# Finer waits for the first batch's stacks, another order of the first work, and the layer norm's pieces at slots 6 to 8

## What was changed

Three things change.

1. **Stacks by groups.** The DMAs of the first batch's stacks count on four new semaphores, one for each group of four heads, nine DMAs each; TensorE waits for one group ahead of heads 0, 4, 8 and 12 of that batch. All other batches count as before.
2. **Order at the start.** SyncE issues the load of `x_new` of batch 1 ahead of the 24 late constants (it then waits there until batch 0 is normalised). GpSimd prepares k and q of batch 0 before it waits for the late constants and takes the power for `guide_norms`. VectorE takes the values' two turns of batch 0 before it waits for the late constants and makes the products of `guide_products`.
3. **Tables.** Statistics piece 2 goes from behind (7, 0) to behind (6, 3), piece 3 from (7, 1) to (7, 0), the aggregation from (7, 2) to (7, 1). The four normalised tiles go from (8, 1), (8, 2), (8, 3), (9, 0) to (8, 0), (8, 1), (8, 2), (8, 3).

```diff
-NXT_STATS_AT = {(6, 0): 0, (6, 2): 1, (7, 0): 2, (7, 1): 3, (7, 2): T}
-NXT_NORMALISE_AT = {(8, 1): 0, (8, 2): 1, (8, 3): 2, (9, 0): 3}
+NXT_STATS_AT = {(6, 0): 0, (6, 2): 1, (6, 3): 2, (7, 0): 3, (7, 1): T}
+NXT_NORMALISE_AT = {(8, t): t for t in range(T)}
...
-        q_in = by_parity("q_in", nexts, 6 * NG * 16)
-        k_in = by_parity("k_in", nexts, 3 * NG * 16)
+        first_in = [sem(f"first_stacks_in{g}") for g in range(NG)]
+        FIRST_IN = (6 + 3) * 16
+        next_stacks = (nexts[0], lambda s: [(0, ())] if s else [])
+        q_in = by_parity("q_in", next_stacks, 6 * NG * 16)
+        k_in = by_parity("k_in", next_stacks, 3 * NG * 16)
...
-                                 ).then_inc(k_in[B.n % 2].sem, 16)
+                                 ).then_inc(first_in[g] if B.first else k_in[B.n % 2].sem, 16)
...
-                                 ).then_inc(q_in[B.n % 2].sem, 16)
+                                 ).then_inc(first_in[g] if B.first else q_in[B.n % 2].sem, 16)
...
             def first(B):
                 if B.s == 0:
-                    load_x(B + 1)
                     for side in "kq":
                         store_parts(B, OWN, side)
...
                 sp.dma_start(dst, src).then_inc(early_in, 16)
+            load_x(Batch(0, 1))
             for dst, src in loads:
...
                     deviation(B, OWN)
                     deviation(B + 1, OWN)
+                    for side in "kq":
+                        prepare(B, OWN, side)
                     rest_in(pool)
                     pool.wait_ge(g_step, 2)
                     nc.gpsimd.tensor_tensor(guide_norms[:, 0, :], guide_norms[:, 1, :], minus_half[:, 0:H],
                                             ALU.pow).then_inc(g_step, 1)
-                    for side in "kq":
-                        prepare(B, OWN, side)
                     deviation(B + 2, OWN)
...
                     layer_norm(B, OWN)
                     layer_norm(B + 1, OWN)
+                    take_turn(B, "v", 0)
+                    take_turn(B, "v", 1)
                     rest_in(dve)
                     guide_products()
-                    take_turn(B, "v", 0)
-                    take_turn(B, "v", 1)
                     layer_norm(B + 2, OWN)
...
             def max_tiles(B, h, tiles):
...
-                if h == 0 and 0 in tiles:
+                if B.first and h % G == 0 and 0 in tiles:
+                    pe.wait_ge(first_in[h // G], FIRST_IN)
+                elif h == 0 and 0 in tiles:
```

## What the kernel has to compute

```python
x = x + attn_a(layernorm(x), Wq, bq, Wk, bk, Wv, bv, Wo, bo)   # causal mask
x = x + ffn(layernorm(x), g_info, W_qkv, W_proj, b_proj)       # two classes of positions
x = x + attn_b(layernorm(x), Wqkv, Wo)                          # rotary q and k
x = x + ffn(layernorm(x), g_info, W_qkv, W_proj, b_proj)

# inside each block, per sequence and head
scores = einsum('qd,kd->qk', q, k) * scale   (+ mask)
out    = softmax(scores) @ v                  -> all heads together @ Wo + bo
```

## The kernel as it stood

| | us |
|---|---|
| runs before, device time | 4595.83 (median of 3), 4589.55 to 4609.39 |
| profiled execution, device time | 4589.67 |
| its span, first to last instruction | 4587.8 |
| TensorE busy in it | 4295.0 |
| VectorE busy | 3130.3 |
| ScalarE busy | 2505.1 |
| GpSimd busy | 1657.8 |

### One profiled run, no edit

How to read it: one execution, slowest core, us unless ns; L and a number is a source line. 1 busy time by engine, 2 the same in 40 slices (tenths; PEclk the granted TensorE clock), 3 DMA queues, 4 the chain that set the end, 5 groups by cost and what they waited for, 6 DMA issues and landing times.

```text
span 4587.8 us, 70665 instructions
## 1 busy us (share of the span) xinstructions
PE 4295.0 (94%) x26116; PEld 1911.1 (42%) x26116; DVE 3130.3 (68%) x6572; ACT 2505.1 (55%) x3362; POOL 1657.8 (36%) x922
## 2 busy tenths in 40 slices
PE   5999999999889999999999999999999699999999
PEld 2555555555423433343443333333333233333333
DVE  3655656555376777677777776777766388888886
ACT  2555555555445555555555566566666266666665
POOL 3356565554513443535445243343343300000000
PEclk8999999999989999999999999999999799999999
DMA  5454454544332434343343443443443233333331
GB/s 155 135 174 140 153 163 135 178 142 131 110 96 80 127 99 120 90 124 107 103 123 104 123 129 91 127 120 96 132 113 102 87 85 92 89 94 92 91 93 39
DMA packets 302610, 525.56 MB, mean 115 GB/s; under 512 B 58360, under 2 KB 236476, under 8 KB 285884
## 3 DMA queue, kind: packets, MB, share of 16 engines
q1 hardware_dynamic: 259772, 485.39, 36.6%
q10 hardware_dynamic: 42496, 35.66, 2.4%
HBM read 317.30 MB, written 201.46 MB: 113 GB/s over the span
## 4 chain that ended last, share of the span: by engine, by line
PE 77%; DVE 17%; issue 3%; POOL 1%; DMA 1%; SPq 1%; ACT 1%; DVEq 0%; POOLq 0%
PE o_ps L1266 18%; PE scores L1227 17%; DVE neg_max L898 12%; PE scores_t L1245 11%; PE turn_ps L1298 10%; PE turn_ps L1272 6%; PE turn_ps L1352 5%; PE turn_ps L1305 5%; PE turn_ps L1310 1%; DVE xn L866 1%; PE scores L1230 1%; PE scores_t L1248 1%; PE turn_ps L1316 1%; DVE shift_parts L908 1%; DVE bn L848 1%
## 5 line engine op out<-in xcount | busy, mean ns | idle before, releaser
L898 DVE TENSOR_REDUCE neg_max<-scores 128x1 f32<-128x512 f32 (+3 forms) x4096 | 2454.4, 634 | 1113.2 <-PE scores L1227 679.6
L1096 ACT ACTIVATE probs<-scores_t 128x1024 f32<-128x1024 f32 (+2 forms) x2048 | 1850.9, 943 | 1106.6 <-PE scores_t L1245 870.9
L1227 PE MATMUL scores<-k_stack,q_stack 98*128 98x512 bf16 (+4 forms) x4096 | 1287.5, 369 | 108.1 <-DVE neg_max L898 48.6
L1245 PE MATMUL scores_t<-q_stack,k_stack 100*128 100x512 bf16 (+3 forms) x4096 | 1028.7, 362 | 3.3 <-DMA q_stack<-shift_rows 2.7
L1266 PE MATMUL o_ps<-probs,values 128*32 128x512 f32 (+1 forms) x8192 | 1012.4, 565 | 0.1
L1227 PEld LDWEIGHTS scores<-k_stack,q_stack 96*128 96x128 bf16 (+1 forms) x4096 | 360.4, 97 | 1306.9 <-DVE neg_max L898 993.3
L1245 PEld LDWEIGHTS scores_t<-q_stack,k_stack 100*128 100x128 bf16 x4096 | 393.7, 98 | 447.5 <-issue 119.0
L750 POOL TENSOR_TENSOR parts<-qk_f,parts 128x1024 bf16<-128x1024 f32 x128 | 273.1, 2133 | 487.8 <-ACT parts L1142 464.2
L770 POOL TENSOR_TENSOR sim_inv<-sim_parts,minus_half 128x64 f32<-128x64 f32 x32 | 337.7, 10552 | 197.1 <-DVE sim_parts L979 197.1
L763 POOL TENSOR_TENSOR x_res<-x_res,o_bias_s 128x1024 f32<-128x1024 f32 x32 | 75.6, 2364 | 915.1 <-DMA x_res<-x_after 915.1
L718 POOL TENSOR_SCALAR var_eps<-mean_var 128x4 f32<-128x4 f32 x64 | 14.7, 230 | 963.4 <-DVE mean_var L855 963.4
(11 more groups left out here) (113 smaller groups left out, 4095.1 us busy)
## 6 DMA issues: line engine op xcount, KB each, us to landing
q_stack<-q_parts SPq DMA_DIRECT2D x1536, 64.0 KB, 2.7
values<-v_stage SPq DMA_DIRECT2D x64, 1024.0 KB, 4.0
values<-values SPq DMA_DIRECT2D x64, 1024.0 KB, 6.2
k_parts<-parts SPq DMA_DIRECT2D x192, 256.0 KB, 2.7
q_parts<-parts SPq DMA_DIRECT2D x192, 256.0 KB, 4.4
k_stack<-k_parts SPq DMA_DIRECT2D x256, 192.0 KB, 3.2
k_stack<-k_parts SPq DMA_DIRECT2D x256, 128.0 KB, 3.2
x_after<-x_res ACTq DMA_DIRECT2D x48, 512.0 KB, 2.9
```

Source lines behind the costliest of these rows:

```text
L898: nc.vector.tensor_reduce(neg_max[:, h % G, t:t + 1], bank[:, 0:n], AX.X, ALU.max, negate=True).then_inc(max_done.sem, 1)
L1096: nc.scalar.activation(probs[c][:, h % G, 0:n], st[i][:, 0:n], ACT.Exp).then_inc(exp_done.sem, 1)
L1227: last = nc.tensor.matmul(bank[:, 0:n], q[0:r, h, t * P:(t + 1) * P], k[0:r, h, 0:n], start=True, stop=kind != CAUSAL)
L1245: last = nc.tensor.matmul(st[i][:, off:off + L - q0], k[0:ROWS, h, kt * P:(kt + 1) * P], q[0:ROWS, h, q0:L], start=True, stop=kind != CAUSAL)
```

## Expected

TensorE (77% busy) sets the pace, with VectorE counting where TensorE waits. Start 13.2 + first stage 4.5 + second 9.0 + third 19.2 = 45.9 off the profiled 4589.67 gives 4543.8; forecast 4545 us, range 4526 to 4566.

## Timing with the edit

Change in run time: -1.0%.

The changed kernel takes **4553.16 us** (median of 4, 4540.22 to 4567.15) against 4597.68 (median of 4) for the kernel before: the ratio is 0.9895, with a 95% interval of 0.9865 to 0.9925. I had said 4545. Measured again later, it took 4560.64 against 4617.85, ratio 0.9872 (0.9852 to 0.9892).

What follows compares the result with a forecast made beforehand.

Steps and rivals of the forecast that it cites:

- Start, 13.2 predicted: Program start: first maximum comes at about 61.4 instead of 74.59, bound by VectorE's layer norm of batch 2; 13.2 us.
- the queue's gain, 6.1: Start: the store of q and the SP queue behind it go out 6.1 us earlier, as GpSimd prepares sooner.
- The rival that the layer norm isn't held: Start: batch 2's layer norm is not slowed by GpSimd's preparation; 5.5 us more, about 4539; chance 8%.
- First stage, 0.3 a body: First-stage bodies: the first `nx` turn waits 0.3 of its 0.5 us less; 15 bodies give 4.5 us.
- Second stage, 0.6 a body: Second-stage bodies: the first `nx` turn waits 0.6 of its 0.85 us less; 15 bodies give 9.0 us.
- Third stage, 1.2 a body: Third-stage bodies: the first `nx` turn starts about 1.2 us earlier; 16 bodies give 19.2 us.
- (a): VectorE, slots 8 and 9: maximum m(9,0) goes behind the last normalised tile instead of ahead; 0.61 us a body.
- (b): VectorE, third stage: statistic 2 fits the idle gap ahead of maximum m(7,0) and is free; 0.33 us a body.
- (c): VectorE, third stage: an earlier normalised tile fills the idle time ahead of maximum m(8,2); 0.29 us a body.
- After `nx` TensorE has no row with a wait before the group's shifts: Later in the body: nothing is late next, so all of the later body follows at the new time.
- The bodies giving it back: Rival: time won at `nx` is waited for again in the same body, only the start stays; 4576; chance 9%.
- Slower by pieces that meet GpSimd: Rival: moved normalised tiles wait for GpSimd's preparation steps, 5.5 us a body; 4631; chance 3%.

Runs made afterwards that it cites:

- after_again: The changed kernel run once more without edits, for a second profile: 4560.64 us against 4617.85 for the kernel before, ratio 0.9872.
- late_norm: The changed kernel with batch 2's four normalised tiles behind the maxima of head 1 instead of ahead of head 0: 4551.96 us, ratio 0.9873 to the kernel before.
- norm_only: The changed kernel with the old statistics table, so only the normalised tiles are moved in the tables: 4557.92 us, one run.
- stats_only: The changed kernel with the old table of the normalised tiles, so only statistics and aggregation are moved in the tables: 4586.51 us, one run.
- reduces: The changed kernel with VectorE's two shift instructions, a cast and a two-input subtraction, written as three one-input reductions: 4516.14 us, ratio 0.9778 to the kernel before.
- short_rotary: The changed kernel with GpSimd's second-stage rotary preparation cut to one column of 512, for timing alone: 4486.06 us, one run.
- late_reduces: The changed kernel with shifts as three reductions and batch 2's normalised tiles behind head 1's maxima: 4505.59 us, ratio 0.9762 to the kernel before.

## Review

### Why the prediction came out as it did

- **Start, 13.2 predicted.** The mechanism was right in each step: layer norm held at 6.92, first maximum right behind it, two tiles written beforehand and a wait of 5.08. The size was 14.9, and 14.1 to 16.7 over the traces with this start. The term that was too small is the queue's gain, 6.1. It took the arrival of the first `x_new` and the speed of the q and k products as fixed at what one trace had; both are drawn anew in each execution. In `after_again`, where the products are as slow as in before, the gain is 14.2, about the 13.2 and the 0.9 by which VectorE's first statistic was earlier. The rival that the layer norm isn't held was wrong, and `late_norm` shows what it would have been worth, about 5 us. The rule on GPSIMD Engine Reference in the Trainium skill, section Specifications, by which the 6.92 stays, held.
- **First stage, 0.3 a body.** Measured 0.37, all of it from the normalised tiles (`norm_only` 0.41, `stats_only` -0.04).
- **Second stage, 0.6 a body.** The undisturbed body gained 0.61. But this term was added to a stage whose time doesn't repeat.
- **Third stage, 1.2 a body.** Measured 1.24. Of the split (a) 0.61, (b) 0.33, (c) 0.29, (b) was measured alone as 0.32, and (a) and (c), 0.90, as the other 0.92. The prediction's remark that aggregation and first tile move together, so that GpSimd keeps its time, was needed: with the tiles alone 0.30 of it is lost.
- **Later waits.** "After `nx` TensorE has no row with a wait before the group's shifts" stopped reading just ahead of the stall that mattered. GpSimd's steps stood beside VectorE's shifts in the trace of before, with 35.9 us of TensorE's waiting in the second stage.
- **The sum, where it was off.** 4545 was predicted and 4553.16 came, inside the range and 8.2 above. The clean gains add up to 14.9 + 15 x 0.37 + 15 x 0.61 + 16 x 1.24 = 49.4, not 45.9. Between the two medians stand 44.5, or 57.2 in the second comparison; that 45.9 lies 1.4 from the first is in part luck, since the medians carry the excess of both kernels. The step that was off is the last one, "I expect the new median a little above my sum": it added 1.2. But 4589.67 was the low end of the kernel before, 8.0 under its median beside after, and 20 to 28 under its medians in the experiments. These 8.0 less 1.2 are 6.8 of the 8.2, the gain is the other 1.4. Taken from the median on record then, 4595.83 - 45.9 = 4549.9; from the later one of four runs, 4597.68, 4551.8. The excess fits a low base, though I could see that only with the later traces: the profiled execution of before had 27.5, the nine others with the shift and GpSimd's steps unchanged have 31.8 to 45.6.
- **Rivals.** None came true. The bodies giving it back, 4576, is near what the two traces of before and after alone would suggest, with 22.5 for the whole; the body periods show that the bodies kept what they won, and the ten traces that the excess comes with either table. Slower by pieces that meet GpSimd (3%): no normalised tile in a body was longer than before. It was the shifts that met GpSimd, in both kernels.

What stays open: why the clock falls in some bodies and not in others, with the same stall of 1.5 ahead of it; and the changes of stage. The one between the first and second took 154.4 to 160.1 us over the traces, the one between the third and fourth 153.8 to 160.3, with no order that follows the edits. Between before and after they make +5.1 (of the +8.2 in the table above) and -5.3, and I tried nothing on them. Nor is it shown whether the new tables add a few us to the excess.

### What to carry to other kernels

Before adding gains to one profiled time, read the body periods of its trace: where some are longer than the others, sum against the undisturbed one, and take the excess as a term of its own with a range, since the next execution draws it anew. Read a moved piece's gain as what no longer stands ahead of the waited-for instruction, less any new wait for its own input: move what makes that input along with it. And where a tiny VectorE instruction on the critical path is sometimes ten times too long, look at what GpSimd runs at that moment, and try it as another instruction, ahead of moving anything.

### What I had not expected of the hardware

- Of VectorE's small instructions on SBUF, 128x16, beside GpSimd steps of 2.1 to 2.3 us: a cast from f32 to bf16 is held (0.17 to 1.66), a two-input step is held (0.17 to 2.27), a reduction never is (0.17 to 0.19, 192 of them, 87 inside a GpSimd step). The cast has one input like the reduction. Beside GpSimd's power of 10.56 us on 128x64 neither cast nor two-input step is held (0.17, 28 of each in after).
- A stall of 1.5 us of a TensorE that is busy for 67.9 of 70.7 us is followed, in some bodies, by 3.4 us at a granted clock of 0.50 in which it was busy throughout, and in others by nothing. With the stall taken away (`reduces`, `short_rotary`) it didn't happen once in the stage. In two executions of the same program it struck different bodies. The runs of after spread over 27 us (4540.22 to 4567.15) and those of `reduces` over 7.5, so part of the spread may go with it; but those of `late_reduces`, without any long body in its trace, spread over 14.5.
